# A graph kernel's search for node ranges: heads taken from destinations already on the chip, ranks by a histogram

**Profile.** One profiled execution on the slowest core, in us unless ns is written; L12 is line 12 of the kernel. 1 busy time (PEld: TensorE's weight loads), 2 busy tenths in 40 slices (PEclk: granted clock), 3 DMA queues, 4 the chain that ended last, 5 costly groups with the idle time before them and its releaser, 6 DMA issues.

```text
span 1064.1 us, 24234 instructions
## 1 busy us (share of the span) xinstructions
PE 953.3 (90%) x9842; PEld 635.4 (60%) x9842; DVE 702.3 (66%) x1223; ACT 605.1 (57%) x1361; POOL 395.7 (37%) x214
## 2 busy tenths in 40 slices
PE   3676666559999999999999999999999999999996
PEld 2665666546766667666666665555555555555554
DVE  3668766689999999999999992223333333333333
ACT  2999456268898888899898983122222221122122
POOL 3567304655962567666583370001000000000000
PEclk9988988957999999999999999999999999999997
DMA  9999999416554566665554701257777777777710
GB/s 270 345 407 359 349 310 381 158 40 200 180 181 166 172 210 221 222 208 173 166 173 159 231 2 34 73 175 239 244 247 246 240 245 247 246 246 246 247 35 18
DMA packets 210580, 221.06 MB, mean 208 GB/s; under 512 B 7070, under 2 KB 186578, under 8 KB 210331
## 3 DMA queue, kind: packets, MB, share of 16 engines
q1 hardware_dynamic: 196991, 204.22, 57.1%
q0 software_dynamic: 4944, 10.26, 3.0%
q10 hardware_dynamic: 8524, 4.94, 1.5%
HBM read 140.63 MB, written 75.55 MB: 203 GB/s over the span
## 4 chain that ended last, share of the span: by engine, by line
PE 72%; DVE 4%; ACT 3%; issue 1%; POOL 0%; POOLq 0%
PE dense_p L1620 47%; PE win_p L1612 12%; PE win_p L1708 4%; PE win_p L1716 2%; PE win_p L1699 2%; DVE st L1451 2%; ACT uv L1490 1%; DVE adj_all L1451 1%; PE lin_p L1675 1%; PE win_p L1684 1%; PE lin_p L1637 1%; ACT adj_all L1576 1%; PE code_p L1600 1%; ACT total L1494 1%; PE win_p L1723 1%
## 5 line engine op out<-in xcount | busy, mean ns | idle before, releaser
L1576 ACT CAST adj_all<-win_p 128x392 f16<-128x392 f32 x784 | 347.4, 497 | 43.3 <-PE win_p L1612 18.6
L1620 PE MATMUL dense_p<-adj_all,g_all 128*128 128x448 f16 x1372 | 362.8, 351 | 0.2 <-ACT adj_all L1576 0.2
L1612 PEld LDWEIGHTS win_p<-adj_all,st 128*128 128x128 f16 x3136 | 214.9, 101 | 135.9 <-DVE adj_all L1451 23.7
L1620 PE MATMUL dense_p<-adj_all,total 128*128 128x448 f16 x1372 | 275.0, 353 | 0.0
L1612 PE MATMUL win_p<-adj_all,st 128*128 128x98 f16 x3136 | 256.5, 213 | 15.8 <-DVE adj_all L1451 10.5
L1451 DVE TENSOR_TENSOR st<-iota_lo,code 128x2048 f16<-128x2048 f16 x196 | 242.0, 1235 | 3.5 <-ACT code L1475 3.5
L1620 PEld LDWEIGHTS dense_p<-adj_all,total 128*128 128x128 f16 x1372 | 133.0, 98 | 135.3 <-issue 26.6
L1451 DVE TENSOR_TENSOR adj_all<-iota_mv,code 128x1568 f16<-128x1568 f16 x196 | 191.9, 979 | 0.0
L751 PE MATMUL agg_p<-ahot,arows 128*64 128x64 f32 x3240 | 121.4, 242 | 43.7 <-DVE ahot L478 15.1
L751 PEld LDWEIGHTS agg_p<-ahot,arows 128*64 128x64 f32 x3240 | 116.0, 156 | 50.0 <-issue 49.5
L1278 POOL CAST start_i<-start 112x2 int32<-112x2 f32 x12 | 94.5, 7879 | 78.9 <-PE code_p L1600 78.9
(11 more groups left out here) (214 smaller groups left out, 750.5 us busy)
## 6 DMA issues: line engine op xcount, KB each, us to landing
adj_d<-adj_all SPq DMA_DIRECT2D x12, 5488.0 KB, 18.8
adj_all<-adj_d SPq DMA_DIRECT2D x12, 5488.0 KB, 18.6
arows<-in_edge_attr_dram SPq DMA_DIRECT2D x45, 960.0 KB
arows<-in_edge_attr_dram SPq DMA_DIRECT2D x9, 640.0 KB
ql<-h_d SPq DMA_DIRECT2D x14, 224.0 KB, 3.4
uv<-agg SPq DMA_DIRECT2D x28, 112.0 KB, 2.9
h<-in_x_dram SPq DMA_DIRECT2D x4, 768.0 KB
xt<-in_x_dram SPq DMA_DIRECT2D x13, 224.0 KB, 2.8
```

The source lines that it names most:

```text
L1576: nc.scalar.copy(adj[:, b % 2, :, j * GN + k * WN:j * GN + (k + 1) * WN], win_p[:, n % 4, 0:WP * MV].rearrange("p (h d) -> p h d", d=WN)). ...
L1612: ins = nc.tensor.matmul(win_p[:, n % 4, 0:WP * MV] .rearrange("p (h c t) -> p h c t", c=WP, t=PN)[:, :, c, :], st[:, i % 2, k // UW, pair ...
L1620: ins = nc.tensor.matmul(dense_p[:, half, 0:BN], g[:, c, s, :], adj[:, half, c, :], start=(c == 0 and s == 0), stop=(c == HI - 1 and s == 1))
```

**Timings so far.**

| | before |
|---|---|
| time, median of 3 runs | 1073.25 us (1066.89 to 1075.74) |
| the profiled execution | 1066.01 us, its span 1064.1 us |
| mean granted TensorE clock | 0.956 |
| PE, DVE, ACT, POOL busy over the span | 953.3, 702.3, 605.1, 395.7 us |
| first stage, 0 to 216 us: PE, DVE, ACT, POOL busy | 133.5, 143.3, 141.2, 103.6 us |
| ScalarE's count over the heads (`cmp`), 49 times | 69.8 us |
| ScalarE's count within the rows (`again`), 49 times | 19.8 us |
| VectorE's one-hot (`ahot`), 54 times | 85.2 us |

**Computes.**

```python
h = relu(layernorm(x))
# layer 0: two graph convolutions over edges plus one self loop per node
deg = segment_sum(ones, dst) ; dis = rsqrt(max(deg, 1)) ; norm = dis[src] * dis[dst]
h1 = relu(segment_sum((h @ W1)[src] * norm, dst) + b1)
h2 = relu(segment_sum((h1 @ W2)[src] * norm, dst) + b2)
x = x + (h + h2) * 0.5
# layer 1: three dense layers on the node, the sum of its edges' attributes, and u
h = relu(layernorm(x))
agg = segment_sum(edge_attr, dst)                    # 206250 x 64 -> 6250 x 64
h = leaky(concat(h, agg, u[batch]) @ w1 + b1) ; h = leaky(h @ w2 + b2)
return x + h @ w3 + b3
```

**Patch.** The heads are no longer loaded element by element: rows have 160 edges, so that every run of 1,280 edges holds eight heads, and VectorE takes them from `adst`, the destinations that are on the chip for the one-hot matrices. The first nodes of the runs (`base_i`) come from the same tile by a transpose and six copies on ScalarE. The 49 counts over the heads give way to a histogram: one-hot matrices of the heads' two digits, sixteen matrix products that sum them, and three small products that turn the histogram into ranks. ScalarE's queue loads the node features in place of SyncE's. VectorE loads the three columns of a unit with one call that loads several registers. The pieces of the search, of the norm and of the scaling stand at other units, and the counts within the rows stand at other places of ScalarE's stream. The diff, cut to its core:

```diff
+BW = 4
...
-SR = 150
-NSR = E // SR
+SR = 160
+RA = AE // SR
+RT = 2 * RA
+SKIP = -(-OVER // SR)
+LEAD = SKIP * SR - OVER
...
-            norm_p = ps("norm_p", [P, 1], ph)
+            rank_p = ps("rank_p", [P, 512], ph)
+            norm_p, hist_p, order_p = rank_p[:, 0:1], rank_p[:, 64:64 + HI], rank_p[:, 256:256 + HI]
+            tiles_p = rank_p[0:HI, 128:128 + P]
...
-                def load_nodes_part(a, b):
-                    sp.dma_start(h[:, a:b, :], x[a * P:b * P, :].rearrange("(c p) f -> p c f", p=P)).then_inc(s_x, 16)
...
-                    sp.wait_ge(s_heads_p, -(-NSR // 512))
+                    sp.wait_ge(s_digits, 5)
...
-                    if n == AU - 1:
-                        for b in range(4):
-                            load_nodes_part(b * 12, b * 12 + 12)
-                        sp.wait_ge(s_pad, 1)
-                        sp.dma_start(h[0:TAIL, HI - 1, :], x[(HI - 1) * P:N, :]).then_inc(s_x, 16)
-                    elif n == AU + 2:
+                    if n == AU + 2:
...
+                pool.wait_ge(s_rows_i, 1)
                 for k in range(HI):
-                    if k % SB == 0:
-                        pool.wait_ge(s_rows_i, k // SB + 1)
                     if k % SB == 0 and k >= RB * SB:
                         pool.wait_ge(s_recounted, k - (RB - 1) * SB)
                     nc.gpsimd.indirect_dma_start(
-                        out=rows[:, k % (RB * SB), :], out_offset=None, in_=dst.rearrange("(r c) -> r c", c=SR),
+                        out=rows[:, k % (RB * SB), :], out_offset=None, in_=dst.rearrange("(r c) -> r c", c=1),
                         in_offset=bass.IndirectOffsetOnAxis(ap=row_i[:, k:k + 1], axis=0)).then_inc(s_rows[k // SB], 16)
...
-                    at = [dve.value_load(base_i[0:1, bass.ds((i * AU + k) * AQ + q, 1)], min_val=0, max_val=NP)
-                          for q in range(AQ)]
+                    _, at = nc.values_load_multi_w_load_instructions(
+                        base_i[0:1, bass.ds(i * AU + k, 1), 0:AQ].rearrange("a u q -> a (u q)"),
+                        engines=[mybir.EngineType.DVE], min_val=0, max_val=NP)
...
-                dve.wait_ge(s_heads, 16)
-                nc.vector.tensor_copy(heads[:, :], heads_i[:, :]).then_inc(s_heads_f, 1)
+                digits = ((ALU.logical_shift_right, P.bit_length() - 1), (ALU.bitwise_and, P - 1))
+                for d, (op, n) in enumerate(digits):
+                    nc.vector.tensor_scalar(heads_d[:, d, :, :], adst[:, :, 0:AE:SR], n, None, op).then_inc(s_digits, 1)
+                dve.wait_ge(s_digits, 2)
+                for d, (op, n) in enumerate(digits):
+                    nc.vector.tensor_scalar(heads_d[0:1, d, 0, SKIP:RA], adst[0:1, 0, LEAD:AE - OVER:SR], n, None, op
+                                            ).then_inc(s_digits, 1)
+                dve.wait_ge(s_digits, 4)
+                nc.vector.tensor_copy(heads_f[:, :, :], heads_d[:, :, :, :].rearrange("p d t k -> p d (t k)")
+                                      ).then_inc(s_digits, 1)
+                dve.wait_ge(s_digits, 5)
+                nc.vector.memset(heads_f[0:1, 0, 0:SKIP], float(HI)).then_inc(s_digits, 1)
+                dve.wait_ge(s_digits, 6)
+                for d, (hot_d, n) in enumerate(((heads_hi, HI), (heads_lo, P))):
+                    nc.vector.tensor_tensor(hot_d[:, :, :], iota_lo[0:AH, 0:n].unsqueeze(1).to_broadcast([AH, RT, n]),
+                                            heads_f[:, d, :].unsqueeze(2).to_broadcast([AH, RT, n]), ALU.is_equal
+                                            ).then_inc(s_heads_hot, 1)
                 dve.wait_ge(s_targets, 3)
-                nc.vector.tensor_scalar(tgt[:, :], tgt[:, :], -0.5, None, ALU.add).then_inc(s_heads_b, 1)
+                nc.vector.tensor_scalar(tgt[:, :], tgt[:, :], -0.5, None, ALU.add).then_inc(s_halfway, 1)
...
-                dve.wait_ge(s_base, 32)
+                dve.wait_ge(s_base, 6)
                 make_hot(0, 0, 0)
                 make_hot(0, 0, 1)
-                dve.wait_ge(s_heads_p, -(-NSR // 512))
-                nc.vector.tensor_copy(heads_b[:, :], heads_p[:, 0:NSR]).then_inc(s_heads_b, 1)
...
-                    elif m == 19:
+                        dve.wait_ge(s_w, 32)
+                        nc.vector.tensor_tensor(square[:, :], W1_sb[:, :], W1_sb[:, :], ALU.mult).then_inc(s_square, 1)
+                        nc.vector.memset(ones_p[:, :], 1.0).then_inc(s_square, 1)
+                    elif m == 10:
...
-                    elif m == 20:
+                    elif m == 17:
                         dve.wait_ge(s_recounted, HI)
                         ch.link(nc.vector.tensor_scalar(cnt2[:, :], sign2[:, :], 0.5, SR / 2.0, ALU.mult, ALU.add))
-                        nc.vector.scalar_tensor_tensor(out=cnt[:, 0:HI], in0=cnt[:, 0:HI], scalar=float(SR),
-                                                       in1=cnt2[:, :], op0=ALU.mult, op1=ALU.add).then_inc(s_first, 1)
-                    elif m == 22:
+                        nc.vector.tensor_tensor(cnt[:, 0:HI], cnt[:, 0:HI], cnt2[:, :], ALU.add).then_inc(s_first, 1)
...
-                    elif m == 23:
+                    elif m == 20:
...
-                    elif m == 29:
+                    elif m == 28:
...
-                def count_rows(b):
-
-                    for k in range(b * SB, (b + 1) * SB):
-                        if k >= CR:
-                            act.wait_ge(s_counted, k - CR + 1)
-                        nc.scalar.activation(cmp[:, k % CR, :], heads_b[:, :], ACT.Sign, bias=tgt[:, k:k + 1], scale=-1.0,
-                                             accum_out=sign[:, k:k + 1]).then_inc(s_counted, 1)
...
-                with nc.allow_non_contiguous_dma(reason="one element of each row or tile, once"):
-                    act.dma_start(heads_i[:, :], dst.rearrange("(a r c) -> a r c", a=1, c=SR)[:, :, 0]
-                                  ).then_inc(s_heads, 16)
-                    act.dma_start(base_i[:, 1:AT], dst[AE - OVER:E].rearrange("(a t e) -> a t e", a=1, e=AE)[:, :, 0]
-                                  ).then_inc(s_base, 16)
-                    act.dma_start(base_i[:, 0:1], dst[0:1].rearrange("(a e) -> a e", a=1)).then_inc(s_base, 16)
...
-                act.wait_ge(s_heads_b, 2)
-                for b in range(HI // SB):
-                    count_rows(b)
-                    if b >= 2:
-                        recount_rows(b - 2)
-                for b in range(HI // SB - 2, HI // SB):
+                act.wait_ge(s_small_p, 2)
+                for t in range(2):
+                    for k in range(AQ):
+                        u, q = divmod(2 * k + t, AQ)
+                        nc.scalar.copy(base_i[:, u::2, q], base_p[:, t * AH + k:(t + 1) * AH:AQ]).then_inc(s_base, 1)
+                act.wait_ge(s_hist_p, 1)
+                nc.scalar.copy(hist[:, :], hist_p[:, :]).then_inc(s_hist, 1)
+                act.wait_ge(s_hist_p, 2)
+                nc.scalar.copy(tiles[:, :], tiles_p[:, :]).then_inc(s_hist, 1)
+                act.wait_ge(s_hist_p, 3)
+                act.wait_ge(s_targets, 3)
+                nc.scalar.activation(row_i[:, :], order_p[:, :], ACT.Relu, bias=half[:, :], scale=float(SR)
+                                     ).then_inc(s_rows_i, 1)
+                nc.scalar.activation(cnt[:, 0:HI], order_p[:, :], ACT.Relu, bias=half[:, :], scale=float(SR)
+                                     ).then_inc(s_row_f, 1)
+                for c in range(0, HI - 1, 12):
+                    act.dma_start(h[:, c:c + 12, :], x[c * P:(c + 12) * P, :].rearrange("(c p) f -> p c f", p=P)
+                                  ).then_inc(s_x, 16)
+                act.wait_ge(s_pad, 1)
+                act.dma_start(h[0:TAIL, HI - 1, :], x[(HI - 1) * P:N, :]).then_inc(s_x, 16)
+                act.wait_ge(s_halfway, 1)
+                for b in range(HI // SB - 2):
                     recount_rows(b)
...
+                recount_rows(HI // SB - 2)
...
-                    if i == 4:
+                    if i == 3:
+                        recount_rows(HI // SB - 1)
+                    if i == 6:
...
+                    nc.tensor.transpose(base_p[:, t * AH:(t + 1) * AH], base_q[:, t:t + 1], ident[0:AH, 0:AH]
...
-                pe.wait_ge(s_heads_f, 1)
-                for a in range(0, NSR, 512):
-                    part = slice(a, min(a + 512, NSR))
-                    nc.tensor.matmul(heads_p[:, part], ones[:, :], heads[:, part], start=True, stop=True
-                                     ).then_inc(s_heads_p, 1)
-                pe.wait_ge(s_heads_b, 2)
+                pe.wait_ge(s_heads_hot, 2)
+                for t in range(RT):
+                    ins = nc.tensor.matmul(hist_p[:, :], heads_lo[:, t, :], heads_hi[:, t, :],
+                                           start=(t == 0), stop=(t == RT - 1))
+                ins.then_inc(s_hist_p, 1)
+                pe.wait_ge(s_hist, 1)
```

(87 more changed lines are left out.)

12 lines of the change are left out of this document (removed).

**Predicted.** Only the first stage changes, ended by the attribute stream and GpSimd's chain; what follows is TensorE-bound and keeps its length. Start 8 us, register loads 5 us, node features and fewer stalls 2 us: 15 us, so 1058 us, between 1047 and 1068 us.

**Effect.** The edit saved 0.89% of the run time.

The changed kernel takes 1062.24 us (median of 24 runs, 1053.51 to 1068.13) against 1072.87 us (median of 24 runs, 1063.34 to 1077.60): a ratio of 0.9911, with a 95% interval from 0.9883 to 0.9939. The profiled execution took 1056.19 us, its span is 1054.4 us; that of the kernel before is 1064.1 us.

The account below looks back on a forecast made before the run.

Parts of the forecast that it names:

- the likeliest outcome named: Whole kernel: faster by over 1%, chance 0.70; within 1% had 0.22, slower 0.08.
- two chains end the first stage together: First stage's end: attribute stream at 212.6 us, GpSimd's code fetch at 213.8 us; both must come forward for a gain.
- The start of the stream: First stage's start: destinations some 7 us sooner, histogram about 4 us replacing a broadcast of about 6 us; 8 us sooner.
- the slow start of the DMA engines: Kernel's start: DMA engines saturated at only 107 GB/s, put down to element-wise loads of heads and first nodes.
- The register loads: Each addition waits 0.44 us; shorter load gives up to 0.3 us in 54 units, 16 us, counted as 5 us.
- The discount: Attribute stream: 16 us from shorter register loads counted as only 5 us, as DMA engines are full until about 195 us.
- The node features off SyncE's queue: First stage's attribute stream: together with fewer stalls, 2 us more gained.
- The way to no gain that the prediction named: First stage: node loads hold ScalarE, counts come late, VectorE and TensorE stand, full DMA engines set the end; then 1075 us.
- GpSimd's chain, put at 16 us sooner: First stage's scaling chain: three units earlier, about 8 us, plus 8 us at the start; keeps up with the stream.
- ScalarE's 70 us of counts: First stage: the counts lie beside the path and bring nothing directly.

Follow-up runs that it names:

- a run where ScalarE started late: Kernel before with only VectorE's one call for a unit's three columns, base_i padded and its element-wise load cut into five; ratio 1.0034 (0.9990 to 1.0079).

**Why the prediction was right or wrong.**

The kernel became 0.9% faster, and the main cause is the one call with which VectorE loads three registers. Put alone into the kernel before, it starts the second stage 5.8 us sooner, out of 10.85 us for the whole change, at a ratio of 0.9950 (0.9930 to 0.9971); with the three single loads put back into the changed kernel the second stage starts 7.4 us later and the gain is gone (0.9995, 0.9954 to 1.0037). Where the rest of the 10.85 us comes from was not isolated part by part.

The forecast was 1058 us, 15 us less, between 1047 and 1068 us, with a chance of 0.70 for over 1%. The measured 1062.24 us lies in the range, the direction is right and the place too: the second stage kept its length (850.2 us against 849.0 us). The size was too large, 15 us against 10.85 us in the profiles and 0.9% in the runs, and the likeliest outcome named was the wrong one, for the gain stayed within 1%. By its terms:

- That two chains end the first stage together, the attribute stream and GpSimd's scaling and code fetch, and that both must come forward: right. They ended at 212.6 and 213.8 us and now end at 202.5 and 202.0 us. With the pieces of the search, the norm and the scaling back at their old units the stream ended 5.1 us sooner and GpSimd's chain alone held the second stage back until 207.7 us.
- The start of the stream, put at 8 us: VectorE's first addition comes 7.1 us sooner. What of that lasts is less. By the starts of the additions the stream leads that of the kernel before by 9.0 us at unit 12 and by -0.8 us at unit 22, of 54. The element-wise loads, put back into a kernel in which the node features come on SyncE's queue, cost 3.2 us at the stage's end; what the histogram gives in place of the broadcast was not measured by itself. That the slow start of the DMA engines came from the element-wise loads is borne out: without them the first ten microseconds moved 253 GB/s in place of 107, and 113 GB/s with them put back.
- The register loads, put at 5 us out of 16 us because the DMA engines were full until 195 us: near, 5.8 us alone and 7.4 us within the change. The discount was right in kind, for an addition's wait became 0.23 us shorter, which in 54 units would be 12.4 us.
- The node features off SyncE's queue, put with fewer stalls at 2 us gained: this is the step that failed. On ScalarE's queue the features let VectorE wait 5.97 us in the middle of the stream; back on SyncE's queue the wait was gone and the second stage started 4.5 us sooner. The prediction had looked at the queue that was relieved and not at when the reader needs the data. The page "Trainium Kernel Development and Optimization" of the Trainium skill, section "Key Constraints", says that DMAs from the SyncE, ScalarE and GpSimd queues share the same 16 engines and interleave, and that issuing from several saves only issue time. The trace agrees on the sharing: between 40 and 60 us the DMA share is 1.05 with the features on ScalarE's queue and 1.03 with them on SyncE's. That only issue time changes it does not bear out: on ScalarE's queue the features landed at 65.8 us, on SyncE's they were there at 62.1 us without a wait.
- The way to no gain that the prediction named, ScalarE held by issuing the node loads until its counts come late: only its first step came. ScalarE was held until 45.2 us, but its counts within the rows ended by 118.6 us, and VectorE took them at 132.0 us without a wait.
- GpSimd's chain, put at 16 us sooner, so that it keeps up: it does. It starts 19.2 us sooner but ends 11.8 us sooner, since its fetches now fall into the busy time of the DMA engines: the first waits 6.00 us in place of 2.00 us.
- ScalarE's 70 us of counts, said to bring nothing directly: in the kernel before all its counts end at 127.4 us, its root for the norm at 128.9 us, and VectorE takes that at 136.7 us, so that holds there. But the slack is thin: in a run where ScalarE started late VectorE waited 12.8 us for it. What freeing ScalarE is worth within the change was not measured by itself.

That the total came as near as it did is in part luck. The parts, each measured in single profiles and in different kernels, depend on each other: with the features on ScalarE's queue the element-wise loads put back cost 12.5 us and the whole gain (1.0011, 0.9964 to 1.0058), because VectorE's wait for the features grew from 5.97 to 18.06 us; with the features on SyncE's queue they cost 3.2 us. So the terms can't simply be added up to the 10.85 us.

**What to carry to other kernels.**

An idle gap of a few tenths of a microsecond that recurs in every turn of a loop is worth more than its share of a busy table suggests: 0.23 us in 54 turns gave 5.8 us here, although the DMA engines looked full. When a load is moved to another queue, find out when its reader comes: the queue that was relieved gains nothing if the reader then waits. And where two chains end a stage together, a change of places that speeds one and slows the other has to be judged by the later end.

**What the runs showed of the hardware that had not been expected.**

GpSimd has a long stall early in the second stage, in every profile: one issue of an indirect DMA that takes 41.30 us. In some executions a small copy behind it takes 15.6 to 15.7 us as well. The timeline of GpSimd in the changed kernel:

```profile
241.33 41.30 POOL L1301 DMA_INDIRECT ql<-ql_d,start_i  x1 [0.27 <-POOL start_i L1298]
...
287.63 0.19 POOL L1306 COPY ql<-loops 112x8 f32<-112x8 f32 x1 [3.09 <-DMA ql<-ql_d,start_i]
```

and in the changed kernel with the node features on SyncE's queue:

```profile
237.40 41.30 POOL L1304 DMA_INDIRECT ql<-ql_d,start_i  x1 [0.27 <-POOL start_i L1301]
...
284.21 15.69 POOL L1309 COPY ql<-loops 112x8 f32<-112x8 f32 x1 [4.25 <-DMA ql<-ql_d,start_i]
```

The same instruction takes 0.19 or 15.69 us, and with it the second stage takes 850.2 or 858.6 us. Nothing in these traces shows what GpSimd does in that time. Five of the nine profiles have the long copy, with a second stage of 858.0 to 859.0 us, and four the short one, with 849.0 to 850.2 us.

A load of four-byte elements can also hold the engine that issues it: 161 elements in one DMA took 4.19 us of ScalarE's queue in the kernel before, and 159 of the same elements in three DMAs took 12.97 us. The number of elements alone doesn't set this, for the 1,375 heads, issued just before in one DMA, took 1.42 us in the kernel before.
